# Long load rows, and a grouped convolution in groups of 20 rows

**Profiler page.** One profiled execution on the slowest core, in us unless ns is written; L12 is line 12 of the kernel. 1 busy time (PEld: TensorE's weight loads), 2 busy tenths in 40 slices (PEclk: granted clock), 3 DMA queues, 4 the chain that ended last, 5 costly groups with the idle time before them and its releaser, 6 DMA issues. The chain is left out here.

```text
span 2353.8 us, 75176 instructions
## 1 busy us (share of the span) xinstructions
PE 2040.5 (87%) x30482; PEld 1082.7 (46%) x30482; DVE 1701.4 (72%) x3497; ACT 1166.2 (50%) x2603; POOL 1070.6 (45%) x1234
## 2 busy tenths in 40 slices
PE   6599979997999799985999169898999999999996
PEld 5455545554555455543655123343444443333332
DVE  4598998899898989893433578887676766555553
ACT  6577656665666566751222245453443433333330
POOL 0287767776777677765920264332222211111100
PEclk8799999999999999996999579999999999999997
DMA  8301111111111011111222677785444444444444
GB/s 233 109 25 49 36 46 36 50 36 45 37 49 36 32 50 38 47 33 50 100 98 95 250 248 222 235 241 147 140 136 125 128 135 109 122 123 124 123 101 105
DMA packets 259007, 243.82 MB, mean 104 GB/s; under 512 B 124784, under 2 KB 230512, under 8 KB 258672
## 3 DMA queue, kind: packets, MB, share of 16 engines
q1 hardware_dynamic: 258672, 239.09, 33.6%
HBM read 92.45 MB, written 89.65 MB: 77 GB/s over the span
## 5 line engine op out<-in xcount | busy, mean ns | idle before, releaser
L1226 POOL TENSOR_SCALAR l_x<-l_x,l_scale,l_shift 128x384 f32<-128x384 f32 x192 | 150.2, 782 | 594.2 <-PE banks L1644 589.4
L435 POOL TENSOR_TENSOR at_prob<-at_prob,at_inv 128x512 f32<-128x512 f32 x288 | 294.2, 1042 | 116.5 <-DVE at_inv L575 111.3
L501 ACT ACTIVATE at_prob<-at_prob 128x512 f32<-128x512 f32 x288 | 181.9, 632 | 306.9 <-DVE at_prob L565 306.8
L1602 PE MATMUL banks<-l_a,l_taps 128*32 128x384 f32 x3456 | 312.7, 493 | 19.7 <-ACT l_r L1298 19.7
L1617 PE MATMUL banks<-l_above,l_taps 128*32 128x384 f32 x1728 | 307.6, 489 | 3.3 <-issue 2.1
L1617 PE MATMUL banks<-l_below,l_taps 128*32 128x384 f32 x1728 | 306.3, 489 | 0.0
L1309 ACT ACTIVATE l_above<-l_below 96x384 f32<-96x384 f32 x144 | 75.4, 524 | 440.3 <-DVE l_below L1488 228.6
L617 PE MATMUL banks<-at_xn,at_w 128*64 128x256 f32 x2336 | 286.0, 387 | 1.8 <-ACT at_xn L453 1.4
L1474 DVE COPY l_old<-l_a 32x384 f32<-32x384 f32 x576 | 243.6, 423 | 11.4
L656 PE MATMUL banks<-const,at_prob 128*128 128x128 f32 x1152 | 184.4, 287 | 51.6 <-POOL at_prob L435 50.8
L416 POOL TENSOR_TENSOR at_turn<-at_turn,at_tables 128x256 f32<-128x256 f32 x292 | 215.3, 759 | 1.0 <-ACT at_turn L472 0.9
(11 more groups left out here) (160 smaller groups left out, 3607.4 us busy)
## 6 DMA issues: line engine op xcount, KB each, us to landing
l_x<-both SPq DMA_DIRECT2D x48, 768.0 KB, 4.7
l_rows<-l_r SPq DMA_DIRECT2D x768, 48.0 KB, 2.0
l_work<-both SPq DMA_DIRECT2D x36, 768.0 KB, 6.0
at_k_bd<-at_k SPq DMA_DIRECT2D x584, 32.0 KB, 1.8
load_raw<-in_x SPq DMA_DIRECT2D x36, 512.0 KB, 4.8
both<-c_y SPq DMA_DIRECT2D x96, 192.0 KB
both<-l_x SPq DMA_DIRECT2D x24, 768.0 KB, 4.0
out<-l_x SPq DMA_DIRECT2D x24, 768.0 KB, 4.5
```

The lines of the kernel that those rows point to most:

```text
L435: nc.gpsimd.tensor_tensor(prob[i][p][:, :, :], prob[i][p][:, :, :], inv[i][p][:, :].unsqueeze(2).broadcast_to([P, HEADS, WIN]), ALU.mult). ...
L501: nc.scalar.activation(prob[j % 2][p][:, :, :], prob[j % 2][p][:, :, :], ACT.Exp).then_inc(s["exped"], 1)
L1602: last = nc.tensor.matmul(grid(acc(k)[block_rows(c), :]), e[kind_of(k)][:, dy + 1, dx, :], a[:, k % A_RING, rows_, dx:dx + SIDE], start=(d ...
```

**Timings so far.**

| | us |
|---|---|
| median of 3 runs | 2349.58 (2347.5 to 2351.88) |
| the profiled execution: its own time | 2355.57 |
| the profiled execution: its span | 2353.8 |
| TensorE busy | 2040.5 (87%) |
| VectorE busy | 1701.4 (72%) |
| ScalarE busy | 1166.2 (50%) |
| GpSimd busy | 1070.6 (45%) |

**Reference program.**

```python
x = x + attention(_gn(x))       # windowed attention, 8 heads
x = x + conv_bn(_gn(x))         # the stage changed here
x = x + dense_stack(_gn(x))     # twice, with different weights
...
# _gn: group norm over 32 groups of 4 channels; conv_bn:
y = jax.lax.conv_general_dilated(x, w, window_strides=(1, 1), padding='SAME', dimension_numbers=('NHWC', 'HWIO', 'NHWC'), feature_group_count=GROUPS) + b
mean = jnp.mean(y, axis=(0, 1, 2))
var = jnp.var(y, axis=(0, 1, 2))
y = (y - mean) * jax.lax.rsqrt(var + EPS) * gamma + beta
return jax.nn.relu(y)
```

**Modification.** The load takes 8 consecutive tokens per partition, one row of 4 KB; the eviction writes in strides, so that the tokens of the resident x keep their order, and the loops are unrolled, with eight PSUM banks in turn instead of six. The attention weights are fetched at the end of the load stage. The convolution works in groups of 20 rows (four row blocks of 5 rows, and 4 rows in the last group of an image), 20 groups in all; vector and scalar centre the first two groups, GpSimd the others. y is stored by row block, 32 partitions in a transfer, after all four evictions of a group. The preparation of the dense stacks' weights starts one step earlier.

```diff
-        x_v = x_dram.rearrange("(g i t p) c -> p i t g c", i=LOAD_RING, t=LOAD_T, p=P)
+        x_v = x_dram.rearrange("(g p t) c -> p g (t c)", t=LOAD_T, p=P)
...
         @block.sync
         def _(sp):
-            sp.dma_start(sh.const[:, :], const_dram).then_inc(const_in, 16)
-            with sp.Fori(0, rounds) as g:
-                for i in range(LOAD_RING):
-                    sp.wait_ge(turned, g * CHUNKS + 2 * i + 2)
-                    sp.dma_start(raw[:, i], x_v[:, i, :, bass.ds(g, 1), :].rearrange("p t g c -> p (t g) c"))\
-                        .then_inc(raw_in[i], 16)
+            for n, (tile, dram) in enumerate(first_drams):
+                if n == 1:
+                    for g in range(spans):
+                        i = g % LOAD_RING
+                        if g >= LOAD_RING:
+                            sp.wait_ge(turned, 2 * (g - LOAD_RING + 1))
+                        sp.dma_start(raw[:, i].rearrange("p t c -> p (t c)"), x_v[:, g, :]).then_inc(raw_in[i], 16)
+                sp.dma_start(tile[:, :], dram).then_inc(late_in if n else const_in, 16)
+            sp.wait_ge(late_in, 16 * (len(first_drams) - 1))
...
         @block.scalar
         def _(act):
-            act.sem_inc(kept, CHUNKS)
-            with act.Fori(0, rounds) as g:
-                for n in range(CHUNKS):
-                    chunk = g * CHUNKS + n
-                    act.wait_ge(turned, chunk + 1 + CHUNKS)
-                    nc.scalar.activation(sh.x[:, bass.ds(chunk * BANK, BANK)], sh.bank[n][:, :],
-                                         ACT.Copy).then_inc(kept, 1)
+            for n in range(2 * spans):
+                g, half = n // 2, n % 2
+                act.wait_ge(turned, n + 1)
+                out = sh.x[:, g * LOAD_SPAN:(g + 1) * LOAD_SPAN].rearrange("p (n t) -> p n t", t=LOAD_T)
+                nc.scalar.activation(out[:, :, 4 * half:4 * half + 4],
+                                     sh.bank[n % 8].rearrange("p (t n) -> p n t", t=4), ACT.Copy).then_inc(kept, 1)
...
             for n in range(2 * spans):
+                dve.wait_ge(kept, n // 2 * 2 + 2)
+                nc.vector.bn_stats(sh.stats[:, n * 6:(n + 1) * 6], sh.x[:, n * BANK:(n + 1) * BANK]).then_inc(counted, 1)
...
-            sp.dma_start(w[:, :], w_dram).then_inc(s["w_in"], 16)
-            sp.dma_start(bias[:, :], b_dram).then_inc(s["w_in"], 16)
-            sp.dma_start(tables[:, :], tables_dram).then_inc(s["w_in"], 16)
...
-            act.wait_ge(s["w_in"], 48)
...
-    return g // 2 - 1 if g % 2 == 0 and 0 < g <= 2 * PREPARES else None
+    return g // 2 if g % 2 == 0 and g < 2 * PREPARES else None
...
-C1_ROWS = C1_T * TR
-C1_SPAN = C1_T * TILE
-C1_GROUPS = IMG // C1_SPAN
+C1_MOST = BANK // SIDE
+C1_ROWS = C1_T * C1_MOST
+C1_GROUPS = -(-SIDE // C1_ROWS)
+
+
+def c1_rows(g):
+
+    return min(C1_MOST, (SIDE - g % C1_GROUPS * C1_ROWS) // C1_T)
+
+
+def c1_span(g):
+    first = g // C1_GROUPS * IMG + g % C1_GROUPS * C1_ROWS * SIDE
+    return slice(first, first + C1_T * c1_rows(g) * SIDE)
...
             for g in range(groups):
-                for r in range(4):
-                    sp.wait_ge(s["y_kept"], 4 * g + r + 1)
-                    sp.dma_start(y_dram[quarter(r), g * C1_SPAN:(g + 1) * C1_SPAN].rearrange("j (c n) -> c j n", c=C1_T),
-                                 y[:, g % Y_RING, r, :]).then_inc(y_out[g % Y_RING], 16)
+                n = c1_rows(g) * SIDE
+                sp.wait_ge(s["y_kept"], 4 * g + 4)
+                for c in range(C1_T):
+                    at = slice(c1_span(g).start + c * n, c1_span(g).start + (c + 1) * n)
+                    sp.dma_start(y_dram[:, at].rearrange("(r j) n -> j r n", r=4),
+                                 y[quarter(c), g % Y_RING, :, 0:n]).then_inc(y_out[g % Y_RING], 16)
...
         @block.gpsimd
         def _(pool):
-            for g in range(groups):
+            for g in range(2, groups):
...
         @block.scalar
         def _(act):
+            at = sh.x[:, c1_span(1)]
+            nc.scalar.activation(at, at, ACT.Identity, bias=sh.gshift[:, 0:1]).then_inc(s["centred_first"], 1)
...
         @block.vector
         def _(dve):
+            at = sh.x[:, c1_span(0)]
+            nc.vector.tensor_scalar(at, at, sh.gshift[:, 0:1], None, ALU.add).then_inc(s["centred_first"], 1)
...
-                pe.wait_ge(s["centred"], g + 1 if at == C1_GROUPS - 1 else g + 2)
+                if g == 0:
+                    pe.wait_ge(s["centred_first"], 2)
+                wait(pe, s["centred"], g - 1 if at == C1_GROUPS - 1 else g)
...
                     for r in range(4):
                         for c in range(C1_T):
-                            top = C1_ROWS * at + TR * c
-                            r0, r1 = max(0, -dy - top), TR - max(0, top + TR + dy - SIDE)
-                            out = sh.bank[4 * (g % 2) + r][quarter(c), 0:TILE].rearrange("p (r c) -> p r c", c=SIDE)
+                            top = C1_ROWS * at + tall * c
+                            r0, r1 = max(0, -dy - top), tall - max(0, top + tall + dy - SIDE)
+                            out = sh.bank[4 * (g % 2) + r][quarter(c), 0:tall * SIDE].rearrange("p (r c) -> p r c",
+                                                                                               c=SIDE)
```

More of the change, by code:

```diff
@@ L154, with load_stage @@
 LOAD_RING = 3
-CHUNKS = 2 * LOAD_RING
-def load_stage(sh, x_dram, const_dram):
+LOAD_SPAN = LOAD_T * P
+def load_stage(sh, x_dram, first_drams):
     nc = sh.nc
-    rounds = sh.tokens // (LOAD_RING * LOAD_T * P)
+    spans = sh.tokens // LOAD_SPAN
     with ExitStack() as ctx:
         raw = sh.sb(ctx, "load_raw", [P, LOAD_RING, LOAD_T, P])
-        const_in = sh.sem("load_const_in")
+        const_in, late_in = sh.sem("load_const_in"), sh.sem("load_late_in")
         raw_in = [sh.sem(f"load_raw_in{i}") for i in range(LOAD_RING)]
         turned, kept, counted = sh.sem("load_turned"), sh.sem("load_kept"), sh.sem("load_counted")
-        x_v = x_dram.rearrange("(g i t p) c -> p i t g c", i=LOAD_RING, t=LOAD_T, p=P)
+        x_v = x_dram.rearrange("(g p t) c -> p g (t c)", t=LOAD_T, p=P)
         block = ctx.enter_context(nc.Block())
@@ L178, in _ @@
+            sp.wait_ge(late_in, 16 * (len(first_drams) - 1))
         @block.tensor
         def _(pe):
-            pe.sem_inc(turned, CHUNKS)
             pe.wait_ge(const_in, 16)
-            with pe.Fori(0, rounds) as g:
-                for n in range(CHUNKS):
[L184 to L192, removed]
+            for n in range(2 * spans):
+                g, half = n // 2, n % 2
+                if half == 0:
+                    pe.wait_ge(raw_in[g % LOAD_RING], 16 * (g // LOAD_RING + 1))
+                wait(pe, kept, n - 7)
+                for t in range(4):
+                    last = nc.tensor.transpose(sh.bank[n % 8][:, t * P:(t + 1) * P],
+                                               raw[:, g % LOAD_RING, 4 * half + t, :], sh.const[:, C_ID:C_ID + P])
+                last.then_inc(turned, 1)
@@ L307, in tile_before, with attention_stage @@
         return self.b * TILES + (self.r - 1) * 4 + 1 + i
-def attention_stage(sh, w_dram, b_dram, tables_dram, x_dram):
+def attention_stage(sh, weights, x_dram):
     nc, B = sh.nc, sh.images
     with ExitStack() as ctx:
-        w = sh.sb(ctx, "at_w", [P, 6 * P])
-        tables = sh.sb(ctx, "at_tables", [P, T_END])
-        bias = sh.sb(ctx, "at_bias", [P, 6])
+        w, bias, tables = weights
         b_out = sh.sb(ctx, "at_b_out", [P, 1])
@@ L336, in attention_stage @@
         s = {n: sh.sem(f"at_{n}") for n in (
-            "w_in", "bv_done", "b_out", "zeroed", "xn", "v", "k",
+            "bv_done", "b_out", "zeroed", "xn", "v", "k",
             "qk", "k_turned", "q_kept", "q_turned",
@@ L530, in _ @@
         def _(dve):
-            dve.wait_ge(s["w_in"], 48)
             dve.wait_ge(s["bv_done"], 1)
@@ L599, in _ @@
         def _(pe):
-            pe.wait_ge(s["w_in"], 48)
             nc.tensor.matmul(ps_p[:, 0:1], w_p, bias[:, 4:5], start=True, stop=True).then_inc(s["bv_done"], 1)
@@ L816, in conv1_stage @@
         pick = sh.sb(ctx, "c1_pick", [P, 4, 4, QUARTER])
-        y = sh.sb(ctx, "c1_y", [P, Y_RING, 4, TILE])
+        y = sh.sb(ctx, "c1_y", [P, Y_RING, 4, C1_MOST * SIDE])
         prepared.begin(sh, ctx)
@@ L820, in conv1_stage @@
         s = {n: sh.sem(f"c1_{n}") for n in (
-            "w_in", "b_in", "picked", "spread", "tables", "centred", "conv", "y_kept", "counted")}
+            "w_in", "b_in", "picked", "spread", "tables", "centred_first", "centred", "conv", "y_kept", "counted")}
         y_out = [sh.sem(f"c1_y_out{i}") for i in range(Y_RING)]
@@ L843, in _ @@
         def _(pool):
-            for g in range(groups):
+            for g in range(2, groups):
                 b = g // C1_GROUPS
-                at = sh.x[:, g * C1_SPAN:(g + 1) * C1_SPAN]
+                at = sh.x[:, c1_span(g)]
```

(26 more changed lines are left out.)

**Effect.** The kernel now needs 1.3% less time.

The kernel after takes 2319.06 us (median of four runs, 2317.36 to 2324.45) against 2348.54 us before, measured beside it: 29.5 us less, a ratio of 0.9873 with a 95% interval of 0.9858 to 0.9888.

What follows compares the result with a forecast made beforehand. It took DMA (about 69 us) and VectorE (46 us) as the load's limits and TensorE as the convolution's bound; 2349.6 - 20 - 3 - 6 - 18 + 2 = 2304.6 us, predicted as 2305 us, range 2285 to 2328 us.

Steps and rivals of the forecast that it cites:

- The load, 20 us less: Load stage: 4 KB rows make transfers cheaper, so it ends at about 66 us instead of 86, 20 us less.
- floor of 69 us: Load: at 230 GB/s with DMA engines 84% busy, the 18.9 MB cannot pass faster than about 69 us.
- The wait for the attention tables, 3 us less: Before attention: ScalarE's 6.3 us wait for the tables goes, but GpSimd's zeroing runs under half of it: 3 us.
- The late start of the matmuls, 6 us less: Convolution start: first matmul 6.41 us late behind GpSimd; vector and scalar in parallel take about 2 us, saving 6 us.
- The matmuls, 18 us less: Convolution, bounded by TensorE: matmuls fall from 6,912 to 5,760, columns stay; 18 us taken between two cases.
- issue sets the pace: Convolution matmuls: if issue set the pace, a sixth of 205 us would go, 34 us.
- columns set it: Convolution matmuls: if columns set the pace, only the gaps and the fixed part would go, some 8 us.
- The last stores, 2 us more: Convolution end: last four stores, issued together after the last eviction, add about 2 us; 786 KB at 230 GB/s is 3.4.
- The way to the other side: stores from 32 partitions five times as slow: Convolution stores of y: DMA share 0.27 would become 1.35, stage 277 us instead of 205, kernel about 2393; slower given 0.04.

**Why the prediction was right, and where it was wrong.**

The main cause of the 29.5 us is the convolution in groups of 20 rows, with its new stores. With the convolution changed alone, the kernel took 2329.17 us against 2356.71 us, 27.5 us less (ratio 0.9878); with the load and the weight fetch changed alone it took 4.3 us less (0.9982). The traces say the same of the convolution: from the end of attention to the next stage it needs 24.0 us less (20.48 + 205.90 + 10.91 us before, 15.12 + 192.09 + 6.12 us after).

The prediction was 2305 us, with the measured 2319 us inside its range and the direction right. Part of that is luck. Its sum was 45 us of gain, 23 of them from the load and its weight fetch and 22 from the convolution; timed alone, the first gave 4.3 us and the second 27.5. The terms, one by one:

- *The load, 20 us less.* Wrong in size, and this is the step that failed: "an end between VectorE's 46 us plus 9 us of start and drain, and the present 86 us". Only VectorE and the DMA engines were named as limits, not the three slots that loaded rows pass through. A transfer lands 4.4 us after its issue, and TensorE needs 1.09 us to turn it and free its slot, a little more with the signals around it; over three slots that is about 1.9 us a transfer, the pace of the trace (67.4 us from the first to the last of 36). With three slots the load could end sooner only if transfers landed sooner, and they went from 4.8 us before to 4.4. In the traces the load ended 5 to 12 us earlier than before, and in timed runs load and weight fetch together gave 4.3 us. With six slots instead of three the load ended at 54.5 us instead of 75.7 and the kernel took 2300.2 us, a ratio of 0.9759 against 0.9873: the gain that the prediction counted was there, behind the slots. With six, the DMA engines ran full (a share that reads as 1.02, at 409 GB/s). The three-slot trace, scaled by its share as the prediction scaled its floor of 69 us (276 GB/s at 0.83), would have promised only about 330 GB/s. The rows of 4 KB alone gave little; with rows of 512 bytes in the new load its end moved from 80 or 81 us to 83.8 us. Whether six slots gain as much with short rows is not shown.
- *The wait for the attention tables, 3 us less.* Right: 12.03 us became 9.12 us.
- *The late start of the matmuls, 6 us less.* Right: 5.4 us; the first two groups are centred in 1.90 and 1.22 us, in parallel.
- *The matmuls, 18 us less, between 34 us (issue sets the pace) and 8 us (columns set it).* 13.8 us were measured, but not because the truth lies between; two opposite effects left about that much. Before, issue did set the pace: a block of 128 matmuls, each with its weight load, started about every 3.75 us, with a gap at nearly every edge. With 480 columns a block has 3.85 us of work, and with the stores of before put back into the changed kernel, 576 matmuls in a row ran at that pace without a gap. There the larger groups shortened the matmuls from 205.90 to 180.56 us, 25.3 us. The new stores take 11.5 us of this back (192.09 us).
- *The last stores, 2 us more.* Wrong in sign: the end became 4.8 us shorter. The prediction took the stores' rate from the load and thought only of their later issue. The flat DMA share of 0.27 over the whole convolution was the sign that it missed: the old stores ran on about a quarter of the engines, and 786 KB of a group took about as long (8.1 us at 97 GB/s) as a group's matmuls (8.4 us from one group's evictions to the next). The new ones come in bursts, mostly of over 180 GB/s. Here the Trainium skill has a rule: "DMA: Bandwidth & Descriptors", section "Why a DMA increments its semaphore by 16 and not by 1", says that a transfer is spread over the largest number up to 16 that divides the slowest dimension of both of its patterns. By it the old store, with the four row blocks outermost in memory, would get four engines, and the new one, with 32 channels outermost, sixteen. The traces agree: a share of 0.24 where the old stores ran alone, with all matmuls done, and eight or nine tenths in the bursts of the new ones.
- *The way to the other side: stores from 32 partitions five times as slow.* It did not happen; they are faster. A loss is there all the same, on another engine: with groups of 16 rows kept and the rest of the change, the new stores among it, the matmuls took 224.54 us, 19 us more than before, and the kernel 2352.20 us, nearly as much as before.

What the gaps are can be read from the instruction queue. They stand at the edges of 128 matmuls and 128 weight loads, 256 instructions, and this queue moved 242 packets of 16.4 KB (3.96 MB) before and 235 after, about as many as TensorE has blocks of 256 instructions (2 x 30,482 / 256 is 238, 2 x 29,330 / 256 is 229). The traces have each packet's time. Before, packets landed at 1140.35, 1144.19 and 1147.85 us, and the weight loads went on at 1141.72, 1145.47 and 1149.26 us, 1.28 to 1.41 us later; of the 47 gaps over 0.4 us from 1100 to 1300 us, 43 end 1.2 to 1.65 us after a packet landed. So the timing says that TensorE waits for its next block of instructions; no run changed the fetches alone. After, the gaps that end inside the bursts follow the same rule (packets landed at 1144.76, 1149.66 and 1154.60 us, and the weight loads went on at 1146.35, 1151.07 and 1155.92 us), but the packets start late: 2.33 and 2.59 us after the weight loads went on at 1146.35 and 1151.07 us, against 1.12 us at 1141.72 and 1145.47 us before. Over the whole stage the median delay was 1.18 us before; after, it was 1.18 us where the transfers were quiet and 2.64 us where they kept over half of the engines busy. The packets don't take longer themselves (1.02 us on average in the bursts, 1.09 us before). So in the bursts the packet of the next block starts late; why it does is not shown. The Trainium skill's "Runtime: NRT & Kernel Launch", section "Instruction fetch mechanics", tells of blocks of 256 instructions fetched ahead, and calls the cost of passing from one to the next "mostly hidden". In this case it is not hidden: with 384 columns TensorE uses a block up (its 128 weight loads pass in 2.9 us) sooner than the next one comes, 3.75 us after the last.

Left open: why the load and the weight fetch, 7 to 14.5 us shorter in single traces, gave only 4.3 us (1.9 to 6.6) in timed runs.

**What to carry to other kernels.**

A ring of buffers has a pace of its own: landing time plus time of use, divided by the slots. Work it out before counting on cheaper transfers. A DMA share that stays flat at a quarter, as here, can be a transfer on a quarter of the engines and not a quiet queue. And where TensorE's gaps stand at every 128 matmuls, look when the packets of the instruction queue land: here fewer and longer matmuls paid more than their columns say, and stores in bursts cost TensorE time without any semaphore between them.

**What the runs showed of the hardware that was not expected.**

Stores that no matmul waits for changed the matmuls' pace: the same 5,760 matmuls took 180.56 us with stores on a quarter of the engines and 192.09 us with stores in bursts on all; the same 6,912 took 205.90 and 224.54 us, though there the weights' preparation also moved by a step. The faster store thus lengthened the matmuls and shortened the end, and only with the larger groups was the balance a gain (26.45 us became 6.12 us at the end, against 11.5 us more in the matmuls).
